# C rows loaded in eight pieces, step sizes of the first half in two token halves, one product for projection and twin

**Profiler page.** One profiled execution on the slowest core, in us unless ns is written; L12 is line 12 of the kernel. 1 busy time (PEld: TensorE's weight loads), 2 busy tenths in 40 slices (PEclk: granted clock), 3 DMA queues, 4 the chain that ended last, 5 costly groups with the idle time before them and its releaser, 6 DMA issues. The chain is left out here.

```text
span 519.7 us, 7173 instructions; the slowest of 8 cores (507.6 to 519.7 us)
## 1 busy us (share of the span) xinstructions
PE 410.5 (79%) x2128; PEld 254.8 (49%) x2128; DVE 422.7 (81%) x788; ACT 346.8 (67%) x594; POOL 344.4 (66%) x267
## 2 busy tenths in 40 slices
PE   7998328777777777777777777788998988998985
PEld 4744314444444444444444444446456866556863
DVE  1747869999999999999999999955687756577843
ACT  2139238888888888888888888961555833535831
POOL 2140399999999999999999999841542423442320
PEclk9699659999999999999999999997997999997999
DMA  7701853333333333333333332001430000030000
GB/s 202 197 2 22 252 202 123 122 122 122 121 122 122 122 124 126 124 127 122 121 132 123 122 127 93 2 0 35 189 81 1 1 1 1 1 82 0 1 1 23
DMA packets 16025, 46.97 MB, mean 90 GB/s; under 512 B 2290, under 2 KB 5028, under 8 KB 15604
## 3 DMA queue, kind: packets, MB, share of 16 engines
q1 hardware_dynamic: 15524, 46.11, 26.6%
q0 software_dynamic: 176, 0.33, 0.4%
q10 hardware_dynamic: 288, 0.08, 0.1%
HBM read 44.11 MB, written 0.57 MB: 86 GB/s over the span
## 5 line engine op out<-in xcount | busy, mean ns | idle before, releaser
L1420 POOL TENSOR_TENSOR arena<-arena 128x836 f32<-128x836 f32 x128 | 248.0, 1959 | 28.8 <-DVE arena L1117 27.8
L1160 DVE TENSOR_TENSOR_SCAN arena<-ps,arena 128x580 f32<-128x580 f32 x128 | 181.9, 1421 | 2.4
L846 ACT ACTIVATE ps<-arena 128x1024 f32<-128x1024 f32 x128 | 143.3, 1119 | 49.0 <-DVE arena L1160 37.7
L550 PE MATMUL ps<-ident,arena 128*128 128x128 f32 x512 | 82.3, 284 | 77.4 <-DVE arena L1160 61.5
L557 PE MATMUL ps<-arena,ident 128*128 128x512 f32 x256 | 132.1, 599 | 0.7 <-ACT arena L856 0.7
L550 PEld LDWEIGHTS ps<-ident,arena 128*128 128x128 f32 x512 | 54.9, 143 | 139.8 <-DVE arena L1160 113.2
L856 ACT ACTIVATE arena<-ps,arena 128x256 f32<-128x256 f32 x256 | 105.1, 460 | 1.3 <-PE ps L550 1.2
L1151 DVE SCALAR_TENSOR_TENSOR arena<-ps,arena 128x444 f32<-128x444 f32 x128 | 76.1, 595 | 0.6 <-DVE arena L1143 0.6
L1471 POOL TENSOR_TENSOR arena<-arena 128x512 f32<-128x512 f32 x18 | 18.7, 1041 | 40.0 <-DVE arena L1287 40.0
L557 PEld LDWEIGHTS ps<-arena,ident 128*128 128x128 f32 x256 | 39.2, 193 | 1.4 <-ACT arena L856 1.4
L1143 DVE TENSOR_TENSOR arena<-ps,arena 128x376 f32<-128x376 f32 x64 | 34.8, 545 | 6.0 <-DMA arena<-b_rows 5.9
(11 more groups left out here) (198 smaller groups left out, 572.8 us busy)
## 6 DMA issues: line engine op xcount, KB each, us to landing
arena<-b_rows SPq DMA_DIRECT2D x64, 512.0 KB, 3.6
arena<-c_rows SPq DMA_DIRECT2D x1, 2176.0 KB, 14.7
arena<-arena SPq DMA_DIRECT2D x4, 512.0 KB, 5.6
first_weights<-in_k_tables SPq DMA_DIRECT2D x1, 1280.0 KB
arena<-in_k_tables SPq DMA_DIRECT2D x1, 1280.0 KB
first_weights<-in_ffn_wqkv SPq DMA_DIRECT2D x1, 768.0 KB
arena<-in_ffn_wqkv SPq DMA_DIRECT2D x1, 768.0 KB
xT<-in_x SPq DMA_DIRECT2D x2, 256.0 KB, 5.0
```

The source lines that it names most:

```text
L550: mm = pe.transpose(bank[:, b * DI + m * P:b * DI + (m + 1) * P], hst[G % STATES][:, m, tokens], ident[:])
L846: act.activation(decay(m), steps[:, m, :], ACT.Exp, scale=A[:, m, G:G + 1]).then_inc(s["da_ok"], 1)
L1160: dve.tensor_tensor_scan(hst[G % STATES][:, m, :], decay(m)[:, WARM:], dBu[G % 3][:, m, WARM:], start[:, G % 2, m:m + 1], ALU.mult, ALU.ad ...
L1420: pool.tensor_tensor(dBu[G % 3][:, m, EARLY:], du[:, m, EARLY:], B_row[G % ROWS_B][:, EARLY:], ALU.mult)\
```

**Old kernel.**

| what | value |
|---|---|
| time before, median of 3 runs | 520.02 us (519.54 to 522.65) |
| profiled execution's own time | 523.76 us |
| its span, slowest core (core 5) | 519.7 us |
| spans of the 8 cores | 507.6 to 519.7 us |
| granted TensorE clock, mean of core 5 | 0.947 |
| busy: TensorE, VectorE, ScalarE, GpSimd | 410.5, 422.7, 346.8, 344.4 us |
| stretch 70 to 345 us (the loop, 275 us): the same | 205.5, 270.8, 238.8, 267.9 us |
| C rows: one load of 2176 KB, issue to landing | 14.7 us |
| B rows: 64 loads of 512 KB, median issue to landing | 3.6 us |

**Task.**

```python
# mixer: u = silu(conv(x W_in) + conv_b); dt_r, B, C = split(u W_xproj)
delta = jax.nn.softplus(dt_r @ W_dt + b_dt)
A = -jnp.exp(A_log)
def step(h, inputs):
    d_t, B_t, C_t, u_t = inputs
    dA = jnp.exp(d_t[:, :, None] * A)
    h = h * dA + (d_t * u_t)[:, :, None] * B_t[:, None, :]
    y_t = jnp.einsum('bdn,bn->bd', h, C_t)
    return (h, y_t)
# attention, rotary part, of each of the two layers
q = q * cos * scale + rotate_half(q) * sin * scale
k = k * cos / scale + rotate_half(k) * sin / scale
```

**Patch.**

- The C rows of the upright tokens are loaded in eight pieces of eight states. The first stands where the one load stood; the next ones are issued behind B rows 4, 12, 20 and so on. GpSimd waits for a piece at the first state of each.
- The first channel half of `u` and its step sizes go in two halves of 512 tokens (`SPANS`): one SiLU for each, one pair of matmuls, abs, exp and linear term, and one series on VectorE. The second channel half stays whole. The relus of both halves and the exponential of A now stand behind the three spans on ScalarE.
- In the projection steps the weights' product and its twin's lie in neighbouring PSUM banks, and VectorE multiplies both with their tables in one instruction.

```diff
--- before.py
+++ after.py
@@ -89,6 +89,8 @@
 UPRIGHT = LIVE - TURNED
 T0 = L - TURNED
 ROWS_B = 4
+C_PIECES = 8
+C_PIECE = NS // C_PIECES
 
 
 
@@ -98,6 +100,8 @@
 TURNS = 4
 DA_BANK = 4
 HT_BANK = 3
+
+SPANS = [(0, slice(0, BANK)), (0, slice(BANK, L)), (1, slice(0, L))]
 UP_BANK = 2
 
 
@@ -293,8 +297,8 @@
         kT = carve3(PAIRS, AW)
         vtok = carve3(NWIN, INNER)
         oT = carve3(PAIRS, OWN)
-        qcos = carve3(2, CW)
-        qsin = carve3(2, CW)
+        qrot = carve(4 * CW).rearrange("p (s a n) -> p s a n", s=2, a=2)
+        qcos, qsin = qrot[:, :, 0, :], qrot[:, :, 1, :]
         qsq = carve3(SQUARES, CW)
         ex, pT, pr = (carve3(2, BANK) for _ in range(3))
         nlog = carve(CW)
...
@@ -320,6 +324,7 @@
             vec_step act_step pool_step marks""".split()
         s = {n: sem(n) for n in names}
         b_in = [sem(f"b_in{k}") for k in range(ROWS_B)]
+        c_in = [sem(f"c_in{k}") for k in range(C_PIECES)]
 
         mod_loads = [(wmod_s, wmod), (ident[:], k_ident)]
         x_in = [s["x0_in"], s["x1_in"]]
@@ -372,16 +377,23 @@
             sp.dma_start(b_rows, bc[0:NS]).then_inc(s["b_out"], 16)
             sp.dma_start(c_rows, bc[NS:2 * NS, WARM:T0]).then_inc(s["c_out"], 16)
             sp.wait_ge(s["b_out"], 16)
+            def c_load(k):
+                states = slice(k * C_PIECE, (k + 1) * C_PIECE)
+                sp.dma_start(C_up[:, states, :], c_rows[states].unsqueeze(0).broadcast_to([P, C_PIECE, UPRIGHT]))\
+                    .then_inc(c_in[k], 16)
+
             for G in range(2):
                 b_load(G)
             sp.wait_ge(s["c_out"], 16)
-            sp.dma_start(C_up, c_rows.unsqueeze(0).broadcast_to([P, NS, UPRIGHT])).then_inc(s["c_in"], 16)
+            c_load(0)
             for G in range(2, ROWS_B):
                 b_load(G)
             for G in range(ROWS_B, NS):
                 sp.wait_ge(s["dbu_ok"], G - ROWS_B + 1)
                 sp.wait_ge(s["dbp_ok"], HALVES * (G - ROWS_B + 1))
                 b_load(G)
+                if G % C_PIECE == ROWS_B and G // C_PIECE + 1 < C_PIECES:
+                    c_load(G // C_PIECE + 1)
 
             sp.wait_ge(s["batch_ok"], NC2)
             for dst, src in layer_loads(1):
@@ -484,13 +496,18 @@
 
 
             pe.wait_ge(s["conv_ok"], 1)
-            for m in range(HALVES):
+            def raw_steps(m, ch):
                 for k in (1, 0):
-                    pe.wait_ge(s["u_ok"], HALVES - k)
-                    for ch in range(NC2):
-                        mm = pe.matmul(ps[:, 2 - 2 * m + ch, :], w_step[:, k, m * P:(m + 1) * P], chunk(u[:, k, :], ch),
-                                       start=(k == 1), stop=(k == 0), skip_group_check=True)
-                mm.then_inc(s["dt_ps"], 1)
+                    mm = pe.matmul(ps[:, 2 - 2 * m + ch, :], w_step[:, k, m * P:(m + 1) * P], chunk(u[:, k, :], ch),
+                                   start=(k == 1), stop=(k == 0), skip_group_check=True)
+                return mm
+
+            pe.wait_ge(s["u_ok"], 2)
+            raw_steps(0, 0).then_inc(s["dt_ps"], 1)
+            pe.wait_ge(s["u_ok"], 3)
+            raw_steps(0, 1).then_inc(s["dt_ps"], 1)
+            raw_steps(1, 0)
+            raw_steps(1, 1).then_inc(s["dt_ps"], 1)
 
             def bc_rows(ch):
 
@@ -606,8 +623,9 @@
                 if j == 0:
                     pe.wait_ge(s["hs_ok"], NC2 * l + ch + 1)
                 pe.wait_ge(s["halves_ok"], STEPS * l + st + 1)
-                pe.matmul(ps[:, st % 2, 0:c1 - c0], w_qkv[l][:, col:col + P], hs[:, c0:c1], start=True, stop=True)
-                pe.matmul(ps[:, 2 + st % 2, 0:c1 - c0], w_rot[l][:, col:col + P], hs[:, c0:c1],
+                bank = 2 * (st % 2)
+                pe.matmul(ps[:, bank, 0:c1 - c0], w_qkv[l][:, col:col + P], hs[:, c0:c1], start=True, stop=True)
+                pe.matmul(ps[:, bank + 1, 0:c1 - c0], w_rot[l][:, col:col + P], hs[:, c0:c1],
                           start=True, stop=True).then_inc(s["qk_ps"], 1)
 
             def values(l, t):
@@ -808,26 +826,28 @@
             act.copy(w_xT, ps[0:RANK, 0, 0:DI]).then_inc(s["wxt_ok"], 1)
             act.wait_ge(s["wstep_ps"], 1)
             act.copy(w_step.rearrange("p a n -> p (a n)"), ps[:, 1, 0:HALVES * DI]).then_inc(s["wstep_ok"], 1)
-            for m, src, ready in ((1, u[:, 1, :], (s["conv_ok"], 1)), (0, banks(0), (s["xc_ps"], NC2))):
+            for m, src, cols, ready in ((0, ps[:, 0, :], slice(0, BANK), (s["xc_ps"], 1)),
+                                        (1, u[:, 1, :], slice(0, L), (s["conv_ok"], 1)),
+                                        (0, ps[:, 1, :], slice(BANK, L), (s["xc_ps"], 2))):
                 act.wait_ge(*ready)
-                act.activation(u[:, m, :], src, ACT.Silu, bias=at["conv_b"][:, m:m + 1]).then_inc(s["u_ok"], 1)
+                act.activation(u[:, m, cols], src, ACT.Silu, bias=at["conv_b"][:, m:m + 1]).then_inc(s["u_ok"], 1)
+            table(act, EXP)
+            for k, (m, cols) in enumerate(SPANS):
+                y = spY[:, m, cols]
+                act.wait_ge(s["dt_ps"], k + 1)
+                act.activation(y, banks(2 - 2 * m)[:, cols], ACT.Abs, bias=at["b_dt"][:, m:m + 1]).then_inc(s["sp_abs"], 1)
+                act.wait_ge(s["sp_abs"], k + 1)
+                act.activation(y, y, ACT.Exp, scale=-1.0).then_inc(s["sp_y"], 1)
+                act.wait_ge(s["sp_y"], k + 1)
+                act.activation(spT[:, m, cols], y, ACT.Identity, scale=-0.25, bias=epsv[:, 4:5]).then_inc(s["sp_t"], 1)
+            for m in range(HALVES):
+                act.activation(banks(2 - 2 * m), banks(2 - 2 * m), ACT.Relu, bias=at["b_dt"][:, m:m + 1])\
+                    .then_inc(s["sp_relu"], 1)
             act.wait_ge(s["mamba_in"], 16 * len(mamba_loads))
-            table(act, EXP)
             own.done(act.activation(A, A, ACT.Exp))
             own.wait()
             act.mul(A, A, -1.0).then_inc(s["a_ok"], 1)
-            for m in range(HALVES):
-                act.wait_ge(s["dt_ps"], m + 1)
-                act.activation(spY[:, m, :], banks(2 - 2 * m), ACT.Abs, bias=at["b_dt"][:, m:m + 1])\
-                    .then_inc(s["sp_abs"], 1)
-                act.wait_ge(s["sp_abs"], m + 1)
-                act.activation(spY[:, m, :], spY[:, m, :], ACT.Exp, scale=-1.0).then_inc(s["sp_y"], 1)
-                act.wait_ge(s["sp_y"], m + 1)
-                act.activation(spT[:, m, :], spY[:, m, :], ACT.Identity, scale=-0.25, bias=epsv[:, 4:5])\
-                    .then_inc(s["sp_t"], 1)
-                act.activation(banks(2 - 2 * m), banks(2 - 2 * m), ACT.Relu, bias=at["b_dt"][:, m:m + 1])\
-                    .then_inc(s["sp_relu"], 1)
-            act.wait_ge(s["sp_y"], HALVES)
+            act.wait_ge(s["sp_y"], len(SPANS))
             table(act, LOG)
             for m in range(HALVES):
                 act.activation(spL[:, m, :], spY[:, m, :], ACT.Ln, bias=epsv[:, 1:2]).then_inc(s["sp_ok"], 1)
@@ -892,7 +912,7 @@
                 if n >= SQUARES:
                     act.wait_ge(s["ss_ps"], (n - SQUARES) // PAIRS + 1)
                 width = CCOLS[st // BLOCKS][1] - CCOLS[st // BLOCKS][0]
-                act.activation(qsq[:, st % SQUARES, 0:width], ps[:, st % 2, 0:width], ACT.Square).then_inc(s["sq_ok"], 1)
+                act.activation(qsq[:, st % SQUARES, 0:width], ps[:, 2 * (st % 2), 0:width], ACT.Square).then_inc(s["sq_ok"], 1)
 
             def value_copy(l, t):
                 n = ATILES * l + t
@@ -1083,9 +1103,10 @@
                     last.then_inc(s["conv_ok"], 1)
 
 
-            def series(m):
-                y, t = spY[:, m, :], spT[:, m, :]
-                dve.wait_ge(s["sp_t"], m + 1)
+            def series(k):
+                m, cols = SPANS[k]
+                y, t = spY[:, m, cols], spT[:, m, cols]
+                dve.wait_ge(s["sp_t"], k + 1)
                 own.done(dve.tensor_tensor(t, t, y, ALU.mult))
                 own.wait()
                 own.done(dve.scalar_tensor_tensor(t, t, -0.5, y, ALU.add, ALU.mult))
@@ -1117,10 +1138,11 @@
                 dve.tensor_tensor(du[:, m, OFF:], steps[:, m, OFF:], u[:, m, OFF:], ALU.mult).then_inc(s["du_ok"], 1)
 
             series(0)
+            series(1)
             for ch in range(NC2):
                 dve.wait_ge(s["bc_ps"], ch + 1)
                 dve.tensor_copy(bc[:, ch * BANK:(ch + 1) * BANK], ps[:, 4 + ch, :]).then_inc(s["bc_ok"], 1)
-            series(1)
+            series(2)
             for m in range(HALVES):
                 step_sizes(m)
                 tails(m)
@@ -1217,9 +1239,8 @@
                 dve.wait_ge(s["raw_ok"], n + 1)
                 if second_heads(n - 1) > 0:
                     dve.wait_ge(s["q_ok"], second_heads(n - 1))
-                dve.tensor_tensor(qcos[:, st % 2, 0:c1 - c0], ps[:, st % 2, 0:c1 - c0], tables[l][:, t, c0:c1], ALU.mult)
-                dve.tensor_tensor(qsin[:, st % 2, 0:c1 - c0], ps[:, 2 + st % 2, 0:c1 - c0], tables[l][:, t + 1, c0:c1],
```

(8 more changed lines are left out.)

**Predicted.** The prediction took the state loop from 70 us on as bound by VectorE, with gains before and behind it. It summed 520.0 - 5.6 - 1.0 = 513.4 us, range 510.0 to 517.0.

**After the run.** Faster: a run takes 1.6% less time than it did.

The changed kernel takes 513.45 us (median), the kernel before 521.11 us beside it; the ratio is 0.9843, 95% interval 0.9811 to 0.9875. The prediction was 513.4 us. One of the changed kernel's four timings (522.84 us, with a lower granted clock on two cores) is left out of the ratio but not of the median, which is 513.11 us without it. The profiled execution took 513.11 us, its span on the slowest core 509.7 us (519.7 before).

A forecast was written before the change was run, and what follows sets the result against it.

The forecast's parts named there:

- C term: Before the loop's first scan: VectorE's wait for the third B row behind the C load goes; 5.9 us, counted as 5.6.
- the lead: In the state loop: GpSimd runs about one 4.3 us turn ahead, so VectorE keeps nearly all its earlier start; 5.6 us.
- The step sizes, counted as 0: Ahead of the loop: first half's series ends sooner, but the logarithm's table load moves from 47.30 to about 48.1; term 0.
- The projections, counted as 1.0 us: Attention projections behind the loop: one product of about 0.82 us replaces two taking 0.88; half of 32 steps on the chain.

**Why the prediction was right.**

**The main cause.** VectorE stood before the first scan of the state loop, because the B row of state 2 was queued behind one load of 2176 KB with all C rows. On eight cores that wait was 0.76 to 5.92 us, the longest on the slowest core. With the C load in pieces and nothing else changed it was 0 on every core, and the kernel took 0.9898 of the time before (0.9864 to 0.9933), 5.3 us less; of the whole change's 0.9843 that is about two thirds. With the C rows still in one load, but issued behind B rows 2 and 3, it was 0.9898 too (0.9840 to 0.9956). So the gain lies in what stands ahead of the row that is wanted next, not in smaller pieces. The Trainium skill, DMA: Bandwidth & Descriptors, section on queues, rings and completion order, says that each DMA engine works through the descriptors of a ring in order; these two runs agree, and show it at 2176 KB against a row of 512 KB.

**The time itself.** The prediction took 6.6 us off 520.02 us; the change took off 1.57%, which is 8.2 us of the 521.11 us that the kernel before took beside it. That the two come to the same 513.4 us within 0.1 is luck: the kernel before ran 1.1 us slower this time, and 1.6 us more were saved than counted.

**The size of the C term.** The prediction took 5.92 us of wait from the slowest core and counted 5.6; with the C load in pieces alone it was 5.3. To read it from the slowest core was right, since that core is the metric, but the prediction gave no such reason. The mean wait was 3.9 us, and core 2, which had waited 0.76 us, went from a span of 507.6 only to 507.3. The change brought the other cores to its level: spans of 507.6 to 519.7 us became 506.8 to 509.7.

**Whether the lead lasts.** The prediction expected that GpSimd, though busy nearly all the time in the loop, would not hold a VectorE that starts 6 us earlier, since it makes its products about one turn of 4.3 us ahead. The loop took 273.10 to 273.12 us before and after on every core, so nothing was given back; the 0.3 us that the prediction deducted weren't needed. But its 4.3 us was read too small, and by it GpSimd would have come too late: 4.3, less the 6.0 us that VectorE comes sooner, plus the 1.05 us that GpSimd comes sooner, is below zero. The room was larger. On core 5, GpSimd's products of state 2 and VectorE's reduction that reads the second of them, before and after:

```profile
69.70 3.85 POOL L1420 TENSOR_TENSOR arena<-arena 128x836 f32<-128x836 f32 x2 [1.05 <-DMA arena<-b_rows]
...
79.98 0.59 DVE L1151 SCALAR_TENSOR_TENSOR arena<-ps,arena 128x444 f32<-128x444 f32 x1
```

```profile
60.09 11.53 POOL L1441 TENSOR_TENSOR arena<-arena 128x836 f32<-128x836 f32 x6 [28.41 <-DVE arena L1138]
...
73.06 0.59 DVE L1173 SCALAR_TENSOR_TENSOR arena<-ps,arena 128x444 f32<-128x444 f32 x1
```

Before, the product was done at 73.55 us, 6.4 us before its reduction; after, at 71.62 us, 1.4 us before, which is 6.4 less 6.0 plus 1.05. From state 2 on, the least room over both products of a state went from 5.7 to 1.05 us on core 5, and in the first two states it came down to 0.5 us. So the change used up nearly all of GpSimd's room: a VectorE that started another 1 us earlier, with GpSimd left as it is, would by these numbers be held by it (an estimate; no run tried it). The end of the loop shows the same, before and after:

```profile
335.32 0.48 POOL L1429 TENSOR_TENSOR arena<-arena 128x136 f32<-128x136 f32 x1
339.28 0.48 POOL L1429 TENSOR_TENSOR arena<-arena 128x136 f32<-128x136 f32 x1 [3.48 <-DVE arena L1160]
343.24 0.48 POOL L1429 TENSOR_TENSOR arena<-arena 128x136 f32<-128x136 f32 x1 [3.48 <-DVE arena L1160]
```

```profile
328.29 3.96 POOL L1441 TENSOR_TENSOR arena<-arena 128x836 f32<-128x836 f32 x2
332.14 0.99 POOL L1452 TENSOR_TENSOR arena<-arena 128x136 f32<-128x136 f32 x2
336.33 0.48 POOL L1452 TENSOR_TENSOR arena<-arena 128x136 f32<-128x136 f32 x1 [3.21 <-DVE arena L1182]
```

Before, GpSimd had both last upright products to wait for; after, it makes two of the last three back to back, because it runs nearly a turn later against VectorE: on core 5 its first upright product started at 71.57 us, 5.0 us behind the end of the scan that it reads (66.55), where before it was 0.1. It catches up slowly, since a turn of its own takes 4.27 us (71.57 us for the first state, 327.85 for the 61st) against VectorE's 4.29: VectorE waited for GpSimd nowhere in the loop behind the first reduction. The last upright product still waits for VectorE, so the loop's end is VectorE's.

**The step sizes, counted as 0.** The prediction said that the split would not bring the step sizes forward, because ScalarE's longer row of work moves the logarithm to where VectorE's own series ended before. Measured: 0.07 us on average, in the changed kernel and with this part alone (ratio 0.9990, 0.9966 to 1.0014), and the reason was the one given. VectorE is through with the first half's series by 42.7 us, and, counted from the convolution's end, has the B and C rows copied 0.8 us earlier; but the last span's raw steps come when they came before, and behind them ScalarE has both relus and A's exponential ahead of the logarithm's table. In the changed kernel VectorE stands idle for 0.64 us ahead of the first step size, put down to ScalarE's logarithm, on all eight cores. With A's exponential back in its old place that idle time was gone on all eight cores, but the first step size came 0.3 us sooner on one core only, the one whose raw steps were on time; on the others TensorE's granted clock had fallen (to 0.81 on core 3 from 40 to 46 us) and it came later. So that ScalarE holds it in the changed kernel is shown on one core, in one execution.

**The projections, counted as 1.0 us.** Two products took 0.89 us from start to end and one takes 0.82; over 32 steps that would be some 2 us, and the prediction put half of it on the chain, without a row for the half. With the one product alone the two stretches were 0.90 us shorter, in the whole change 0.96, so the half was about right. The Trainium skill, VectorE: DVE Perf Modes, section on the TRN2 errata, gives an instruction with a PSUM source a fixed 120 cycles of 0.96 GHz beside the cycles of its elements; an estimate from it is 0.79 us for the 640 elements, where the trace has 0.823. The trace decides, and it agrees better with what the same section gives for an fp32 tensor_tensor add, (N + 151) cycles: an estimate from that is 0.824 us. The saving is less than one such fixed part, as the two instructions had overlapped by 0.08 us.

**What the sum doesn't hold.** The three parts alone give 1.02, 0.16 and 0.10%, together 1.3%, and the whole change 1.57% (1.25 to 1.89). The intervals meet, so no joint effect is shown; and those of the last two parts take in no gain at all, so that their share is read from the stretches and not from the time. In the two profiles another 0.9 us lie on average in the attention of layer 1 (41.58 to 40.64 us). It runs 39.8 us on a core whose TensorE clock stays at 1.00 and up to 42.7 us on others, in the same kernel. After the change, core 2 (42.68 us) and core 0 (39.82 us) by stretch; columns are the stretch, its length, busy us and count of TensorE, its weight loads, VectorE, ScalarE and GpSimd, and then the granted clock, DMA share, GB/s:

```profile
383.00:388.00 5.00, 3.38 (x36) 2.63 (x37) 4.40 (x12) 3.41 (x10) 1.04 (x1) 0.98 0.00 0
388.00:391.00 3.00, 3.00 (x12) 2.05 (x11) 1.75 (x4) 0.27 (x1) 0.49 (x1) 0.50 0.01 3
391.00:394.00 3.00, 3.00 (x15) 2.84 (x15) 1.63 (x4) 1.77 (x5) 1.40 (x2) 0.50 0.00 0
394.00:397.00 3.00, 3.00 (x35) 2.71 (x34) 2.21 (x6) 2.22 (x6) 0.27 (x2) 0.90 0.00 0
```

```profile
384.00:389.00 5.00, 3.14 (x37) 2.28 (x36) 4.76 (x14) 3.11 (x9) 1.04 (x1) 1.00 0.00 0
389.00:392.00 3.00, 2.39 (x16) 2.01 (x17) 2.41 (x7) 1.40 (x4) 0.00 (x0) 1.00 0.01 3
392.00:395.00 3.00, 2.67 (x34) 2.31 (x33) 2.90 (x6) 2.38 (x6) 2.02 (x2) 1.00 0.00 0
```

For 6 us core 2 has its TensorE at 0.50 (1.2 of 2.4 GHz), all of it busy, after a stretch of mixed load that looks like core 0's; it ends this part 2.9 us later. The length of this stretch varies from core to core in the same way in every kernel that was profiled. Whether the change makes such dips rarer is open: with the C load moved and nothing else the mean was 40.64 us, with the C pieces alone 41.42.

**To carry to other kernels.**

Look at the first turn of a loop apart from its steady state: in a loop that waits for nothing, a single wait at the start is kept to the end, and the fix can be the order of two transfers in a queue. Before counting such a wait as won, measure how long the other engine's result lies ready before it is read: here 6.4 us, of which 1.4 are left. On several cores, read the wait on each of them, since the slowest one sets the time and a mean (here 3.9 against 5.9 us) understates what there is to win. And an earlier start on one engine is worth nothing where a second engine's row of work joins at the same point and has grown by as much.

**What was not expected of the hardware.**

The wait behind one and the same queued load differs from core to core, 0.76 to 5.92 us in one execution of one program, and another core is worst in each execution (core 3 with 7.30 us in the one with the single product). Two things make it up. In the kernel before, counted from the convolution's end, the C load landed at 29.5 us on core 2 and at 32.6 on core 5, and the B row behind it 1.3 us later on core 2 and 3.4 us later on core 5. Why the cores differ is open. Against that, 64 turns of the loop took 273.10 to 273.12 us on every core of all kernels profiled, but for two cores that had a wait inside the loop, seven kernels and 54 cores.
